# A graph network with two layer norms on one core: the first norm folded into the weight products behind it

### What does this kernel compute?

```python
x = _layernorm(x + _L0_gnn_ref(x, adj, adj, ...), axis=-1)   # attention layer, ends in a batch norm
x = _layernorm(x + _L1_gnn_ref(x, adj, L1_gnn_weight), axis=-1)

def _layernorm(x, axis=-1, eps=1e-05):
    m = jnp.mean(x, axis=axis, keepdims=True)
    v = jnp.var(x, axis=axis, keepdims=True)
    return (x - m) / jnp.sqrt(v + eps)

def _L1_gnn_ref(x, adj_norm, weight):      # x: 4096 x 256, adj_norm: 4096 x 4096, weight: 4 x 256 x 256
    out = x @ weight[0]
    p = x
    for idx in range(1, 4):
        p = adj_norm @ p
        out = out + p @ weight[idx]
    return out
```

### What does the change do?

Subtracting the mean of a row is a linear map, so it is moved into the weights: the mean over the input features is subtracted from all four weight matrices once (`center_weights`, with the means from TensorE), and an identity is then added to the block of `W0`, which stands for the residual. The factor of the row, one over its standard deviation, is applied where the products leave PSUM. The products are made straight from the transposed chunk `yT` (batch norm applied by ScalarE, transposed input added by VectorE); the chunk is turned to rows for its variance alone. VectorE makes the low part of the fourth product from PSUM. The last chunk's evictions come after the first two casts of the hops, and the hops start while the last splits are still to come. The weights are loaded at the end of the first attention stage, and `cexp` and `crelu` move from the place of the masks into slot 1 of the ring, with waits for it. The last add of `x2` goes.

```diff
+            sp.dma_start(hopw[:].rearrange("p q (k f) -> p q k f", k=4), hop_w).then_inc(hopw_in, 16)
             store_inv(BLOCKS - 1)
...
+                        if b == 0 and t == 1 and isinstance(j, int):
+                            for c in range(2):
+                                sp.wait_ge(chunk["enc"]["h"][c], CHUNKS // 2 + START)
...
+                    elif a and b == 1:
+                        pe.wait_ge(hopw_centered, 1)
...
             mlp("enc", encw)
+            pe.wait_ge(hopw_in, 16)
+            for half in range(2):
+                at = slice(half * 2 * F, (half + 1) * 2 * F)
+                for q in range(PAIRS):
+                    mm = pe.matmul(psB[:, at], mean_of[:], hopw[:, q, at], start=q == 0, stop=q == PAIRS - 1)
+            mm.then_inc(hopw_mean, 1)
...
-            def turn_x2(i, c):
...
+            def turn(ch):
+                c = ch % 2
+                pe.wait_ge(summed[c], ch // 2 + 1)
+                if ch >= 2:
+                    pe.wait_ge(row_stats[c], ch // 2)
                 for t in range(CT):
                     for q in range(PAIRS):
...
+                        at = c * 2 * BANK + t * F + q * P
+                        mm = pe.transpose(psA[:, at:at + P], yT[:, c, q, t * P:(t + 1) * P], ident[:])
                 mm.then_inc(turned[c], 1)
...
+            def row_products(ch, t):
+                c, tile = ch % 2, ch * CT + t
+                if tile >= 2:
+                    pe.wait_ge(q_lo, tile - 1)
+                for half in range(2):
+                    at = (2 * (t % 2) + half) * BANK
                     for q in range(PAIRS):
...
+                        mm = pe.matmul(psB[:, at:at + BANK], yT[:, c, q, t * P:(t + 1) * P],
+                                       hopw[:, q, half * BANK:(half + 1) * BANK], start=q == 0, stop=q == PAIRS - 1)
+                mm.then_inc(prod_mm, 1)
...
+            turn(0)
+            for ch in range(CHUNKS):
+                row_products(ch, 0)
+                row_products(ch, 1)
+                if ch + 1 < CHUNKS:
+                    turn(ch + 1)
+                row_products(ch, 2)
+                row_products(ch, 3)
...
-            pe.wait_ge(q_lo, CHUNKS + START)
-            pe.wait_ge(q_hi, CHUNKS)
+            pe.wait_ge(q_lo, NT - CT)
...
+            act.wait_ge(spilled[1], 16 * APP + START)
             mlp("enc", PARAMS.index("enc_mlp_b"))
...
+            def bn_apply(ch):
+                c = ch % 2
+                if ch >= 2:
+                    act.wait_ge(prod_mm, (ch - 1) * CT)
+                for q in range(PAIRS):
+                    ins = act.activation(yT[:, c, q], hT[:, q, ch * CHUNK:(ch + 1) * CHUNK], ACT.Identity,
+                                         bias=norm[:, 3, q:q + 1], scale=norm[:, 2, q:q + 1])
+                ins.then_inc(bn_applied[c], 1)
...
+            def keep_products(ch):
+                c = ch % 2
+                act.wait_ge(row_rstd_ready, ch + 1)
...
                 for t in range(CT):
                     src = psB[:, 2 * (t % 2) * BANK:2 * (t % 2 + 1) * BANK]
                     act.wait_ge(prod_mm, ch * CT + t + 1)
...
+                    act.activation(products[c][:, t], src[:, 0:HOPS * F], ACT.Copy, scale=row_rstd[:, c, t:t + 1])
+                    act.activation(q0[:, ch * CT + t, 0], src[:, HOPS * F:], ACT.Copy, scale=row_rstd[:, c, t:t + 1]
+                                   ).then_inc(prod_hi, 1)
...
+            for ch in range(CHUNKS):
+                if ch == CHUNKS - 1:
+                    for s in range(2):
+                        cast(0, s)
+                keep_products(ch)
+                if ch + 2 < CHUNKS:
+                    bn_apply(ch + 2)
...
+            def center_weights():
+
+                dve.wait_ge(hopw_mean, 1)
+                for q in range(PAIRS):
+                    ins = dve.tensor_tensor(hopw[:, q], hopw[:, q], psB[:, 0:4 * F], ALU.subtract)
+                ins.then_inc(hopw_centered, 1)
+                dve.wait_ge(hopw_centered, 1)
+                dve.wait_ge(ident_set, 1)
+                for q in range(PAIRS):
+                    here = hopw[:, q, q * P:(q + 1) * P]
+                    ins = dve.tensor_tensor(here, here, ident[:], ALU.add)
+                ins.then_inc(hopw_ready, 1)
+
             for b in range(BLOCKS):
...
                 if b:
                     elu(b - 1)
+                else:
+                    center_weights()
...
+            def add_x(ch):
...
+                dve.tensor_tensor(yT[:, c], yT[:, c], xTc[:, c], ALU.add).then_inc(summed[c], 1)
...
+            def split(ch, t):
+
+                tile = ch * CT + t
+                dve.wait_ge(prod_hi, tile + 1)
+                src = psB[:, 2 * (t % 2) * BANK + HOPS * F:2 * (t % 2 + 1) * BANK]
+                dve.scalar_tensor_tensor(out=q0[:, tile, 1], in0=src, scalar=row_rstd[:, ch % 2, t:t + 1],
+                                         in1=q0[:, tile, 0].bitcast(F32), op0=ALU.mult, op1=ALU.subtract
+                                         ).then_inc(q_lo, 1)
+
+            add_x(0)
+            add_x(1)
+            row_variance(0)
+            for ch in range(CHUNKS):
+                split(ch, 0)
+                split(ch, 1)
+                if ch + 1 < CHUNKS:
+                    row_variance(ch + 1)
+                split(ch, 2)
+                split(ch, 3)
+                if ch + 2 < CHUNKS:
+                    add_x(ch + 2)
...
-                            dve.tensor_tensor(total[:], total[:], x2[:, here], ALU.add).then_inc(sum2, 1)
-                            dve.wait_ge(sum2, 2 * ib + c + 1)
-                            layernorm(CHUNKS + 2 * ib + c, total, total, out_ready)
+                            layernorm(2 * ib + c, total, total, out_ready)
```

More of the change, by code:

```diff
@@ L50, with gnn_kernel @@
 PARAMS = ["enc_g", "enc_b", "enc_mlp_b", "enc_mlp_g", "enc_mlp_beta", "dec_mlp_b", "dec_mlp_g", "dec_mlp_beta"]
-def gnn_kernel(nc, x, xT, adjT, head_w, head_wT, v1, v2_row, params, enc_wT, dec_wT, hop_w, out):
+def gnn_kernel(nc, xT, adjT, head_w, head_wT, v1, v2_row, params, enc_wT, dec_wT, hop_w, out):
     f1_dram = nc.dram_tensor("f1_scratch", [H, N], F32, kind="Internal").ap()
@@ L100, in gnn_kernel @@
     ln_gate = const("ln_gate", [P, 1])
+    row_var = const("row_var", [P, CT])
+    row_rstd = const("row_rstd", [P, 2, CT])
+    mean_of = const("mean_of", [P, P])
     region = const.at
@@ L119, in gnn_kernel @@
     cin = mid("cin", [P, 2, PAIRS, CHUNK])
-    mid = placer(mask_at)
+    ring_at = region + 4 * (PAIRS * N + NT * F + 2 * PAIRS * SPAN)
+    mid = placer(ring_at + 4 * 2 * SPAN)
     cexp = mid("cexp", [P, 2, PAIRS, CHUNK])
@@ L130, in gnn_kernel @@
     q0 = hop("q0", [P, NT, 2, F], F32R)
-    x2 = hop("x2", [P, NT, F])
+    adjr = hop("adjr", [P, 2, STEPS, BANK], F32R)
+    xTc = hop("xTc", [P, 2, PAIRS, CHUNK])
+    xw = hop("xw", [P, 2, CT, F])
     tail = hop.at
     adj8 = hop("adj8", [P, 2, STEPS * BANK], U8, 1)
[L134 to L146, removed]
+    hopw = placer(mask_at)("hopw", [P, PAIRS, 4 * F])
+    total = placer(mask_at + 8 * F * PAIRS * PAIRS)("total", [P, CT, F])
+    prd = placer(region + 4 * PAIRS * N)
+    yT = prd("yT", [P, 2, PAIRS, CHUNK])
+    products = [prd("products0", [P, CT, HOPS * F]), prd("products1", [P, CT, HOPS * F])]
     ctx = ExitStack()
@@ L212, in gnn_kernel @@
         hopw_in = sem("hopw_in")
-        x_in = slots("x_in")
-        normed_ready = slots("normed_ready")
-        turned = slots("turned")
-        summed = slots("summed")
+        hopw_mean = sem("hopw_mean")
+        hopw_centered = sem("hopw_centered")
+        hopw_ready = sem("hopw_ready")
+        xt_in = slots("xt_in")
+        bn_applied = slots("bn_applied")
+        summed = slots("summed")
+        turned = slots("turned")
+        row_stats = slots("row_stats")
+        row_mom = sem("row_mom")
+        row_var_ready = sem("row_var_ready")
+        row_rstd_ready = sem("row_rstd_ready")
+        prod_mm = sem("prod_mm")
+        prod_hi = sem("prod_hi")
+        prod_stored = slots("prod_stored")
+        q_lo = sem("q_lo")
         ln_var = sem("ln_var")
@@ L219, in gnn_kernel @@
         ln_small_done = sem("ln_small_done")
[L220 to L229, removed]
         hop_adj_in = slots("hop_adj_in")
@@ L236, in gnn_kernel @@
         sum1 = sem("sum1")
-        sum2 = sem("sum2")
         hop_hi = sem("hop_hi")
@@ L242, in gnn_kernel @@
         out_free = sem("out_free")
-        reused = [set_mm, set_copied, f1_staged, f1_stored, f2_sum, contracted, adj8_out, spilled, summed,
-                  turned, x2_turned, x2_kept, x2T_ready, hop_evac, cast_done, hop_contracted]
+        reused = [set_mm, set_copied, f1_staged, f1_stored, f2_sum, contracted, adj8_out, spilled,
+                  hop_evac, cast_done, hop_contracted]
         reused = [s for group in reused for s in group]
-        reused += [*prod_free, q_lo, prod_copied, out_free]
+        reused += [out_free]
```

(162 more changed lines are left out.)

### What did one profiled run look like?

How to read it: one execution, slowest core, us unless ns; L and a number is a source line. 1 busy time by engine, 2 the same in 40 slices (tenths; PEclk the granted TensorE clock), 3 DMA queues, 4 the chain that set the end, 5 groups by cost and what they waited for, 6 DMA issues and landing times.

```text
span 2481.6 us, 28828 instructions
## 1 busy us (share of the span) xinstructions
PE 2130.9 (86%) x10052; PEld 1084.6 (44%) x10052; DVE 1348.0 (54%) x1273; ACT 1899.8 (77%) x1014; POOL 31.9 (1%) x41
## 2 busy tenths in 40 slices
PE   5777787778778777779898999869999999999997
PEld 3222222222222222243333333334688888888886
DVE  5878786679878766666666676754011111112222
ACT  4899999999999999659999999623455555555553
POOL 0000000000000000000000000011000000000000
PEclk8999999999999999889999999989999999999999
DMA  4999844479995444348888888322333333333332
GB/s 160 354 325 322 299 196 173 169 284 338 326 342 208 178 195 190 127 150 314 334 322 326 327 322 313 155 85 102 119 90 90 91 89 91 95 89 97 106 106 88
DMA packets 184073, 501.62 MB, mean 202 GB/s; under 512 B 11456, under 2 KB 126272, under 8 KB 156256
## 3 DMA queue, kind: packets, MB, share of 16 engines
q1 hardware_dynamic: 178368, 467.49, 52.8%
q10 hardware_dynamic: 2336, 16.81, 1.9%
q0 software_dynamic: 3328, 16.78, 1.7%
HBM read 329.00 MB, written 172.03 MB: 202 GB/s over the span
## 4 chain that ended last, share of the span: by engine, by line
issue 37%; PE 22%; ACT 17%; DVE 14%; DMA 8%; POOL 1%; DVEq 0%; SPq 0%; ACTq 0%; POOLq 0%
PE psA L466 9%; DVE ring L875 9%; ACT ring L668 7%; ACT ring L682 5%; PE psB L578 4%; PE psB L472 4%; ACT ring L691 3%; DMA mask<-adj_scratch 3%; DMA adj_scratch<-mask 2%; PE psB L466 2%; DMA out_dram<-total 1%; PE psA L435 1%; DMA cin<-in_xT 1%; DMA scores_scratch<-ring 1%; DVE hT L916 1%
## 5 line engine op out<-in xcount | busy, mean ns | idle before, releaser
L875 DVE TENSOR_TENSOR ring<-ring,mask 128x2048 f32<-128x2048 f32 x384 | 862.6, 2288 | 369.4 <-ACT ring L668 204.4
L466 PE MATMUL psA<-ring,lhs 128*64 128x512 f32 x3072 | 708.8, 607 | 239.9 <-DVE ring L875 221.1
L682 ACT ACTIVATE ring<-f_rows,f_half 128x2048 f32<-128x2048 f32 x384 | 746.6, 1990 | 43.5 <-PE psA L466 11.3
L808 ACT ACTIVATE adjr<-adj 128x2048 fp32r<-128x2048 uint8 x192 | 368.0, 1918 | 327.4 <-PE psA L607 161.3
L466 PEld LDWEIGHTS psA<-ring,lhs 128*64 128x64 f32 x3072 | 236.9, 139 | 712.5 <-issue 620.3
L668 ACT ACTIVATE ring<-ring 128x4096 f32<-128x4096 f32 x128 | 461.4, 3604 | 0.0
L607 PE MATMUL psA<-q,adjr 128*128 128x512 f32 (+1 forms) x1536 | 351.8, 390 | 3.4 <-DVE q L1139 3.4
L607 PE MATMUL psB<-q,adjr 128*128 128x512 f32 (+1 forms) x1536 | 350.1, 389 | 0.0
L607 PEld LDWEIGHTS psA<-q,adjr 128*128 128x128 f32 x1536 | 289.3, 188 | 64.6 <-ACT adjr L808 4.3
L607 PEld LDWEIGHTS psB<-q,adjr 128*128 128x128 f32 x1536 | 288.3, 188 | 59.9
L472 PE MATMUL psB<-ring,ones 128*32 128x512 f32 x2048 | 246.2, 598 | 0.0
(11 more groups left out here) (90 smaller groups left out, 739.6 us busy)
## 6 DMA issues: line engine op xcount, KB each, us to landing
scores_scratch<-ring SPq DMA_DIRECT2D x64, 2048.0 KB, 7.5
ring<-scores_scratch SPq DMA_DIRECT2D x64, 2048.0 KB, 8.4
mask<-in_adjT SPq DMA_DIRECT2D x64, 1024.0 KB, 8.7
adj<-adj_scratch SPq DMA_DIRECT2D x192, 256.0 KB, 2.6
mask<-adj_scratch SPq DMA_DIRECT2D x128, 256.0 KB, 6.5
f_rows<-f_scratch ACTq DMA_DIRECT2D x16, 1024.0 KB, 8.1
adj_scratch<-mask SPq DMA_DIRECT2D x64, 256.0 KB, 8.5
xw_scratch<-products POOLq DMA_DIRECT2D x8, 1536.0 KB, 5.9
```

The lines of the kernel that those rows point to most:

```text
L466: mm = pe.matmul(acc[D * hh:D * hh + D, at], lhs[:, t, hh * D:(hh + 1) * D], ring[:, t, hh, at], start=first, stop=last, tile_position=(0, ...
L682: act.activation(ring[:, t, hh], f1_rows[:, q, hh], ACT.Tanh, bias=f2_half[:, ds(j * STEPS + t, 1), 2 * q + hh], scale=0.5).then_inc(tanh_ ...
L808: act.activation(adjr[:, s].rearrange("p t x -> p (t x)"), adj8[:, s], ACT.Copy).then_inc(cast_done[s], 1)
L875: dve.tensor_tensor(ring[:, t, hh], ring[:, t, hh], m, ALU.mult).then_inc(masked[t], 1)
```

### How fast was the old version?

| | |
|---|---|
| median of 3 runs | 2485.97 us (2481.36 to 2486.21) |
| span of the profiled execution | 2481.6 us |
| TensorE matmul busy | 2130.9 us, 86% of the span |
| VectorE busy | 1348.0 us, 54% |
| ScalarE busy | 1899.8 us, 77% |
| GpSimd busy | 31.9 us, 1% |

### What was expected?

TensorE was taken to set the pace: the stage falls from 148.7 to about 129.5 us (19 gained), hops give about 2 and the tail 1.2, against some 3 us of centring; net about 21, so 2465 us, between 2456 and 2474.

### Faster or slower?

The changed kernel takes 2453.43 us (median of 4 runs, 2452.11 to 2454.35), beside 2485.61 us for the kernel before in the same comparison.

The account below looks back on a forecast made before the run.

Parts of the forecast that it names:

- the products: Stage before the first hop matmul: the product matmuls keep TensorE busy for 113.0 us, their number unchanged.
- the transposes: Between the products: one of two sets of 64 goes, 8.8 us; seven sets of eight remain at about 1.1 us.
- the low clock: First products on TensorE: about 3 us for a start at the low clock, within 124 us against 133.8.
- the centring: Start of the second application: some 3 us of VectorE for centring the weights, part of which may show.
- the wait ahead of the first hop: Between last products and first hop matmul: 3.4 us go, because the hop's casts now come during the last chunk.
- The head: Last batch norm coefficient to first product: two scaled copies, an add and transposes, some 5.5 us with waits instead of 14.9.
- Hops and tail: From the first hop on: casts made ahead spare about 2 us, the missing residual add takes 1.2 off the tail.
- The way to the other side: 32 product tiles wait for buffers held by evictions and subtraction: 1 us each leaves 2497 us; 0.02 chance of slower.

Follow-up runs that it names:

- late casts: Against the changed kernel: first two casts of the hops after the last chunk's evictions, hops waiting for all splits; 2458.42 us.
- more centring: Against the changed kernel: four more 128x1024 subtractions on VectorE where the weights are centred, results unread; 2453.91 us.

### Why was the prediction wrong: the direction held, the size did not?

The forecast was 2465 us and the measurement 2453.4. That TensorE would set the pace of the new stage, without a stop, was right; four sizes were too large, those of the products, the transposes, the low clock and the centring.

**The main cause.** The stage between the last batch norm and the first hop matmul fell from 148.7 to 121.5 us, 27.2 of the 30.5 us between the two profiled executions. TensorE's product work in it did not change: 256 matmuls at 0.429 us from start to start, 109.8 us. What went is most of the time ahead of the first product, in which the first layer norm stood (9.6 us), one of the two sets of transposes (5.3 us), and the stops of TensorE behind the first product (12.3 us):

| part of the stage | before, us | after, us |
|---|---|---|
| last coefficient to first product | 14.9 | 5.3 |
| the 256 products, issue | 109.8 | 109.8 |
| sets of transposes behind the first product, 0.88 each | 13: 11.4 | 7: 6.1 |
| rest: TensorE standing, or its first products at the low clock | 12.6 | 0.3 |

The last row of before, taken from issue to issue, is 4.6 us for four waits for the batch norm of the next chunk, 4.4 for three waits for an evicted product, and 3.6 ahead of the first hop matmul. (The view of waits shows 3.6, 3.6 and 3.4, as it counts from the end of a matmul, some 0.17 us after the next one could have been issued.) The forecast named only the last of these among what goes; its sum for the new stage counted no stop, and so took the other seven out unnamed.

Those seven stops are not the layer norm's own. With VectorE's next batch norm put ahead of its split, in the kernel before, three of the four waits for it vanished and none grew, for 3.6 us; the fourth was hidden in that run by slower first products. The three waits for an evicted product stand at the first tile of every second chunk, where the kernel before asks for more than it needs (`before` counts the product tiles ahead of this one):

```python
pe.wait_ge(prod_copied, (before - 1 if c or t >= 2 else 2 * i * CT) + START)
```

Elsewhere TensorE waits for the tile before the last one to be evicted, since there are two buffers; here it waits for the last one too:

```profile
1736.16 0.38 ACT L791 ACTIVATE product<-psB 128x256 f32<-128x256 f32 x1
...
1736.69 7.11 PE L578 MATMUL psB<-hopw,x2T 128*128 128x512 f32 x16 [1.27 <-ACT product L791]
```

The changed kernel writes the loop out and asks for the right tile each time. That this alone would end the three waits is read from the code and the trace; no run tried it. Nor did any run put the whole layer norm back into the loop of the changed kernel.

Of the wait ahead of the first hop, which the forecast put down to the casts, the trace of before shows two ends close together:

```profile
1766.28 3.71 ACT L808 ACTIVATE adjr<-adj 128x2048 fp32r<-128x2048 uint8 x2
...
1767.15 1.23 DVE L1139 TENSOR_TENSOR q<-product,q 128x1024 fp32r<-128x1024 f32 x1
```

The first of the two casts ends near 1768.2 us and the split at 1768.38, so by these rows early casts alone would have left most of the wait; the hops also had to start ahead of the last splits. With both taken back in the changed kernel, the stage grew by 3.9 us and the hops by 2.0.

The other parts were tried on the changed kernel too. With each chunk turned twice the stage grew by 7.3 us, so that a set of transposes is paid for in full once nothing else stops TensorE. With the products waiting for the row factor it grew by 5.2 us, through a single wait at the head: taking the factor behind the products does not relieve every chunk, since later chunks are turned half a chunk ahead. The identity in W0, on the kernel before, shortened the tail by 1.3 us and left the loop as it was.

**"The head is some 5.5 us instead of 14.9": right.** It is 5.27.

**"The new products need 113.0 plus seven sets at 1.1, some 121, and about 3 for the low clock: 124": this step failed.** It measured 116.2, and three terms were too large. The 113.0 us are busy time, in which each uninterrupted group also carries the end of its last matmul; what a full TensorE pays is the distance from start to start, 13.73 us for 32 matmuls, or 109.8 for 256 (3.2 us too much). A set of eight transposes costs 0.88 us of issue and not its 1.1 of busy time (1.6 too much). The low clock cost 0.6 us: the 16 first products took 7.46 us where 6.87 are due at full clock (2.4 too much). That last size is partly luck: in the five traces of the changed kernel and its variants the clock cost these products between 0.1 and 2.4 us, and the forecast showed no row for its 3. (The three measured terms add up to 116.5; the first hop matmul followed the last products 0.4 us earlier than their spacing gives.) The Trainium skill ("TensorE: Matmul & The Clock Gate", "Back-to-back issue gap") says of the spacing of back-to-back matmuls: "This is what matters for sustained throughput." The trace agrees: the mean duration of these matmuls is 595 ns, their spacing 429.

**"Some 3 us of VectorE for centring, part of which may show": it did not show.** The forecast took about 1 us off for it. With four further subtractions of 1.2 us at the same place the total was 0.5 us higher, and VectorE still waited 1.25 us for ScalarE behind them. The stretch ahead of the stage even ended 0.6 us earlier in the changed kernel's trace, which is within what differs from run to run.

**Hops and tail: near enough.** About 2 us were forecast for the hops and 1.3 came (697.1 instead of 698.4 us); in the two other traces with the old start of the hops they took 699.4 and 699.6, from which the gain would be some 2.4. The tail gave 1.3 where 1.2 were forecast.

**The rest of the miss.** The medians lie 32.2 us apart, the profiled executions 30.5; the profiled execution of before was one of its quickest. In it the first eight products ran at a granted clock of 1.00, in 3.4 us; in the two other traces of kernels with the same head they ran at 0.66 and 0.60, in 5.3 and 5.8 us. Put together: about 8 us from the stage, 1 from centring, 2 from the choice of the execution, and 0.6 from the stretch ahead, less 0.7 for the hops: some 11 of the 11.6 us.

**The way to the other side, a stall of 1 us in each product tile, did not come.** Such a stall would have left 2497 us. Two evictions and the split, 0.90, 0.47 and 0.48 us long, fit beside the 3.43 us that TensorE needs for the other buffer, and the view of waits has no row for TensorE in the loop. Only in the last chunk, where the two early casts (3.71 us) stand ahead of an eviction, did the weight loads of a tile come 0.59 us after their turn.

### What carries over to other kernels?

A normalisation in front of a linear operation can be moved behind it: its mean into the weights, its factor into the eviction, its residual into an identity. Here that took 9.6 us off the head and a set of transposes off the engine that sets the pace. Nearly as much (12.3 us) came from stops that the rewriting of the loop ended beside it, and one reordering ended three of them in the old kernel for 3.6 us. So read the view of waits, not only the busy times, and ask of every stop whether an order of work or a wait that asks for too much makes it; such a stop can be mended without the large change. Price what remains on a full engine by the distance from start to start of its instructions in the timeline, not by their busy time or durations. For single microseconds compare the stage in the traces, since the totals here vary by more than that.

### What did the runs show that was not expected?

The price of a cold start of TensorE varies. The first 16 products behind the idle stretch took 7.46 us in the changed kernel, 6.96 with two sets of transposes ahead of them, 7.68 with late casts, 8.68 with more centring, and 9.23 behind the longer wait, where 6.87 are due at full clock. In the three traces with the old head the first eight took 3.4, 5.3 and 5.8 us. The view by stretches shows it as granted clock (columns: stretch, length, then busy us and count of PE, PEld, DVE, ACT and POOL, PEclk, DMA share, GB/s); the changed kernel:

```profile
1607.00:1622.80 15.80, 0.00 (x0) 0.00 (x0) 12.34 (x19) 5.35 (x8) 0.69 (x1) 0.66 0.00 1
1622.80:1633.00 10.20, 10.13 (x33) 5.99 (x34) 3.51 (x11) 2.00 (x3) 1.01 (x1) 0.85 0.32 103
1633.00:1741.00 108.00, 108.00 (x290) 50.42 (x289) 35.03 (x99) 49.14 (x74) 12.86 (x14) 1.00 0.38 132
```

and the one whose products wait for the row factor:

```profile
1605.00:1620.10 15.10, 0.00 (x0) 0.00 (x0) 11.64 (x19) 5.35 (x8) 0.69 (x1) 0.65 0.00 1
1620.10:1634.50 14.40, 11.14 (x24) 5.52 (x25) 3.49 (x11) 1.27 (x2) 1.01 (x1) 0.66 0.22 73
1634.50:1743.00 108.50, 108.50 (x296) 51.14 (x295) 35.02 (x99) 49.88 (x74) 12.86 (x14) 1.00 0.37 131
```

In both, TensorE stands before the second stretch, which is a mixture of the low level of 1.2 GHz and the full one of 2.4 GHz, and the third is at full clock. So a stage of one trace can differ from that of another by some 2 us through the moment at which the clock rises. The 3.4 us of waiting came with 1.8 us of slower products; that the one brought the other is not shown, as the kernel with more centring had 1.2 us of them without a wait.

ScalarE's evictions became longer when they were given the factor of the row: 902 ns instead of 810 for 768 columns, and 467 instead of 378 for 256. The Trainium skill ("ScalarE: Activation LUTs", "What ACT_TABLE_LOAD costs") says that each per-partition pointer operand adds about 93 ns to an activation; the trace agrees, with 92 and 89 ns. It cost nothing here, as ScalarE waits for the products.
